# Cross-attention on eight cores: input chunks of the third and fourth batch loaded and split one group sooner

### What is the reference?

```
x: (32, 512, 640) f32, ctx: (32, 77, 1024) f32      20 heads of 32
q = x @ to_q_w;  k = ctx @ to_k_w;  v = ctx @ to_v_w
p = softmax(q k^T / sqrt(32)) per head
out = merge(p v) @ to_out_w + to_out_b + x
```

### What was edited?

The load of chunk 4 of the third batch (b = 2) moves from group 5 to group 4, beside chunk 3; the five chunks of the fourth batch move from groups 6 to 10 to groups 5 to 9. `X_HIGH_LAST` and `X_LOW` are made from `X_LOAD` by the lines shown, so high and low parts move by a group as well. Amounts of work stay as they are.

```diff
 X_PARTS = ((0, 1), (2, 3), (4,))
-X_LOAD = {2: [(2, 0)], 3: [(2, 1), (2, 2)], 4: [(2, 3)], 5: [(2, 4)]}
-X_LOAD.update({CC + 1 + c: [(3, c)] for c in range(CC)})
+X_LOAD = {2: [(2, 0)], 3: [(2, 1), (2, 2)], 4: [(2, 3), (2, 4)]}
+X_LOAD.update({CC + c: [(3, c)] for c in range(CC)})
 X_HIGH_FIRST = {3: [(1, 4)]}
 X_HIGH_LAST = {1: [(1, 0), (1, 1)], 2: [(1, 2), (1, 3)]}
 X_HIGH_LAST.update({p + 1: chunks for p, chunks in X_LOAD.items()})
 X_LOW = {2: [(1, 0), (1, 1)], 3: [(1, 2), (1, 3), (1, 4)]}
 X_LOW.update({p + 2: chunks for p, chunks in X_LOAD.items()})
```

### What does the profiler show before the change?

How to read it: one execution, slowest core, us unless ns; L and a number is a source line. 1 busy time by engine, 2 the same in 40 slices (tenths; PEclk the granted TensorE clock), 3 DMA queues, 4 the chain that set the end, 5 groups by cost and what they waited for, 6 DMA issues and landing times.

```text
span 236.6 us, 4932 instructions; the slowest of 8 cores (234.4 to 236.6 us)
## 1 busy us (share of the span) xinstructions
PE 223.0 (94%) x1646; PEld 172.4 (73%) x1646; DVE 152.6 (64%) x332; ACT 156.6 (66%) x748; POOL 96.2 (41%) x143
## 2 busy tenths in 40 slices
PE   2999999999999879979999999899999999999984
PEld 2999889987868546656776866667867767767752
DVE  1677715586787695694886775756756757766315
ACT  4566759689968876775965966837747747648110
POOL 2000068565755441553636535516336245265100
PEclk9998899999999999999999999999999999999999
DMA  6999992454429968276464663654546546646415
GB/s 150 297 319 329 321 318 92 117 133 120 109 72 228 259 170 255 53 239 204 144 192 134 215 188 121 177 136 133 136 125 185 122 126 182 151 137 177 122 58 222
DMA packets 17721, 41.24 MB, mean 174 GB/s; under 512 B 2592, under 2 KB 3360, under 8 KB 17696
## 3 DMA queue, kind: packets, MB, share of 16 engines
q1 hardware_dynamic: 13952, 29.52, 44.8%
q0 software_dynamic: 3232, 10.49, 14.7%
q10 hardware_dynamic: 512, 0.92, 1.1%
HBM read 18.96 MB, written 5.24 MB: 102 GB/s over the span
## 4 chain that ended last, share of the span: by engine, by line
PE 87%; DVE 4%; DMA 3%; ACT 2%; issue 2%; ACTq 0%
PE bank L691 28%; PE bank L735 25%; PE bank L707 9%; PE bank L722 8%; PE bank L627 8%; PE bank L660 8%; DMA probs_t<-turned 2%; DMA chunks_raw<-kc 2%; DVE x_raw L574 1%; ACT probs L457 1%; DVE neg_max L538 1%; DVE x_split L533 1%; DVE o_t L563 0%; DVE wo_split L528 0%; ACTq L292 0%
## 5 line engine op out<-in xcount | busy, mean ns | idle before, releaser
L457 ACT ACTIVATE probs<-bank,neg_max 128x77 f32<-128x77 f32 x320 | 99.8, 362 | 20.1 <-DVE neg_max L538 20.1
L371 POOL TENSOR_TENSOR probs<-probs,rsum 128x308 f32<-128x308 f32 x80 | 60.4, 756 | 94.7 <-DVE rsum L544 94.3
L457 ACT ACTIVATION_READ_ACCUMULATOR probs<-bank,neg_max 128x1 f32 x320 | 77.8, 243 | 0.0
L691 PE MATMUL bank<-x_split,wq_split 128*128 128x512 f32 x300 | 74.7, 400 | 2.5 <-DVE x_split L533 2.5
L552 DVE STREAM_TRANSPOSE turned<-probs 128x384 f32<-128x384 f32 x80 | 55.1, 693 | 27.7 <-POOL probs L371 27.7
L735 PE MATMUL bank<-o_t,wo_split 128*128 128x512 f32 x300 | 71.5, 392 | 0.0
L691 PEld LDWEIGHTS bank<-x_split,wq_split 128*128 128x128 f32 x300 | 55.5, 190 | 17.2 <-DVE x_split L533 3.8
L735 PEld LDWEIGHTS bank<-o_t,wo_split 128*128 128x128 f32 x300 | 55.8, 188 | 13.7 <-issue 1.7
L538 DVE TENSOR_REDUCE neg_max<-bank 128x4 f32<-128x308 f32 x80 | 32.6, 470 | 19.7 <-PE bank L707 19.7
L473 ACT ACTIVATE o_t<-bank 128x512 fp32r<-128x512 f32 x20 | 12.2, 612 | 33.6 <-PE bank L722 33.6
L707 PEld LDWEIGHTS bank<-keys,queries 32*128 32x128 f32 x640 | 19.7, 186 | 14.1 <-issue 12.6
(11 more groups left out here) (33 smaller groups left out, 115.8 us busy)
## 6 DMA issues: line engine op xcount, KB each, us to landing
probs_t<-turned SPq DMA_DIRECT2D x78, 192.0 KB, 3.4
tile_out<-x POOLq DMA_DIRECT2D x15, 256.0 KB, 3.2
out<-tile_out POOLq DMA_DIRECT2D x15, 256.0 KB, 2.4
chunks_raw<-kc SPq DMA_DIRECT2D x8, 474.0 KB, 8.1
chunks_raw<-qx SPq DMA_DIRECT2D x5, 576.0 KB, 8.3
x_raw<-x POOLq DMA_DIRECT2D x10, 256.0 KB, 3.1
wo_raw<-wo SPq DMA_DIRECT2D x5, 320.0 KB, 6.5
v_raw_a<-wva SPq DMA_DIRECT2D x4, 384.0 KB, 10.9
```

The costliest lines, as they stand in the source:

```text
L371: nc.gpsimd.tensor_tensor(tiles_of(h), tiles_of(h), rsum[:, n % 2, h, :].unsqueeze(2).to_broadcast([P, QT, N_TXT]), ALU.mult).then_inc(pro ...
L457: last = nc.scalar.activation(tiles_of(h)[:, t, :], bank(h)[:, t * N_TXT:(t + 1) * N_TXT], ACT.Exp, bias=neg_max[:, n % 2, h, t:t + 1], ac ...
L691: last = nc.tensor.matmul(bank_of("Q", n), wq_s[:, w, c, g * P:(g + 1) * P], x_s[:, b % 2, a, c, :], start=c == 0 and i == 0, stop=c == CC ...
```

### What were the times without the change?

| | |
|---|---|
| time, median of 2 runs | 240.25 us (238.67 and 241.84) |
| profiled execution: its time / span of the slowest core | 238.43 us / 236.6 us (cores 234.4 to 236.6) |
| PE busy | 223.0 us, 94% of the span |
| ACT, DVE, POOL busy | 156.6, 152.6, 96.2 us |
| mean granted TensorE clock | 0.987 of full speed |
| chain that ended last | PE 87%, DVE 4%, DMA 3%, ACT 2%, issue 2% |

### What was predicted before the run?

The prediction took TensorE to set the pace, busy without a gap except two waits for VectorE. From 240.25 us, -2.5 + 0.5 = -2.0 us gave 238.2 us, lowered to 237.5 us; range 235.5 to 239.8 us.

### Faster or slower?

The edit saved 1.0% of the run time.

The changed kernel takes 238.34 us (median of 43 runs) beside 240.42 us before (42 runs), 2.1 us less. In some executions the cores of a die show a lower granted clock or the time is over 1.5% above the fastest; the ratios and mean spans in this text leave such executions out. The ratio is 0.990, 95% interval 0.988 to 0.993, which is 2.4 us. The profiled execution of the changed kernel took 236.37 us, its slowest core 234.6 us.

What follows compares the result with a forecast made beforehand.

Steps and rivals of the forecast that it cites:

- The last step down by 0.7 us: Whole kernel: from 238.2 us down to 237.5 us, since the profiled execution took 238.43 and the faster run 238.67 us.
- the subtraction can't be earlier than about 4 us into its group: VectorE, groups 7 and 12: the late subtraction comes behind the maxima and a reciprocal of the same group.
- The term of 2.5 us: Query projections of groups 7 and 12: TensorE's waits of 1.51 and 1.00 us for VectorE should vanish whole.
- nothing downstream takes it back: Behind the removed waits: TensorE stays full and moves of probabilities have slack, so the 2.5 us should stay gained.
- The give-back of 0.5 us in group 5: Chunk 4's load, now in group 4, delays values TensorE waits for: 1.0 us at worst, some 0.5 us in the mean.
- The slow case of the prediction: Chunk 4 lands after 86.7 us, ScalarE's in-order copy holds up group 6's exponentials: 241.8 us; slower by over 2% 0.02.
- the sum came near: Whole kernel: -2.5 + 0.5 = -2.0 us, from 240.25 us to 238.2 us.

### Why was the prediction right, and which of its terms were off?

The prediction was that two waits of TensorE, both for VectorE's late subtraction that completes the last input chunk of a batch, lie on the path that sets the end, and that the change removes them. It forecast 2.5 us gained and 0.5 us given back at the values of group 5, 238.2 us by that sum, and then took 237.5 us because the faster executions lay lower. Measured were 238.34 us, within its range, and a ratio of 0.990, 2.4 us less than before. The last step down by 0.7 us was not borne out.

**Main cause: the two waits were on the path, and moving the two subtractions out of their groups removed them.** The waits of 1.51 us (group 7) and 1.00 us (group 12) stood on every core before and on none after. With the two subtractions alone put ahead of the maxima, and all loads left in place, the time from the scores of group 6 to those of group 13 fell from 66.64 to 66.72 us on the eight cores to 63.56 us on all of them, the mean span of the cores by 2.9 ± 0.3 us and the time to 0.992 of before (0.988 to 0.995); the whole change, timed again on another chip, gave 2.6 ± 0.5 us and 0.990. With the same two put some 2 us later, the waits grew by 4.1 us and the mean span by 7.3 us. What counts is when VectorE finishes, not when the data is loaded. The prediction said that the subtraction can't be earlier than about 4 us into its group. That holds only for the order of VectorE's list: put first, it was done before the projection began.

**The term of 2.5 us was too small: the waits cost 3.1 to 3.2 us.** The chain of the kernel before shows it on core 6, where L707 is the scores and L722 the sum over values. Group 7 with the wait, from its scores to the next sum over values, group 8 without one, and group 12 with its wait:

```profile
99.24 1.10 PE bank L707 x32
...
109.17 1.00 PE bank L722 x8
110.17 1.06 PE bank L707 x32
...
118.25 1.00 PE bank L722 x8
...
146.49 1.10 PE bank L707 x32
...
155.89 0.99 PE bank L722 x8
```

Group 7 takes 109.17 - 99.24 = 9.93 us and group 8 takes 8.08 us, a difference of 1.85 us for a wait that is listed with 1.51 us. Group 12 takes 155.89 - 146.49 = 9.40 us, 1.32 us more for 1.00 us. Each stall costs some 0.3 us beyond its listed idle time; over all eight cores the two waits together cost 3.1 us. The rows show where it lies: fifteen projection matmuls in one run are listed with 3.69 us, but what follows them starts 3.53 us behind their start, so the end of one run overlaps the start of the next. With the stall the twelve and the three are listed with 3.01 and 0.98 us, and what follows starts 5.34 us behind, 1.81 us later. With the fourth batch's half of the change alone, which removes the 1.00 us, the mean span fell by 1.5 ± 0.4 us, in line with 1.32 us, and the time from the scores of group 6 to those of group 13 by 1.3 us.

**The step "nothing downstream takes it back" failed.** It held that the moves of probabilities have slack. The slack of group 6's move was used up from two sides. VectorE now makes two subtractions in the middle of group 6 (1.77 us) where it made one (0.66 us), ahead of the transpositions, so the move is issued 9.9 us behind the scores of group 6 and not 8.9 us. And TensorE, without the stall in group 7, asks for the result 17.2 us behind these scores and not 19.0 us. The new wait was 0.21 us in one profile of the changed kernel and 0.48 us in another, in the mean of eight cores. With the second subtraction put behind the transpositions the move was issued at 8.9 us and no core waited; nor did one where both stalls were gone but nothing had been added ahead of the move. So the later issue is what the wait needs. With a third load in the stretch of full DMA engines the wait was 0.83 us at the same 9.9 us, so something else sets its size as well; what, stays open.

**The give-back of 0.5 us in group 5 was not found.** The prediction expected the load of chunk 4 to delay the values in a stretch of full DMA engines. With one load of x in group 4 the mean wait there was 0.66 to 0.73 us in four profiles, with two loads 0.43, 0.51, 0.63 and 1.52 us, with three loads 0.43 us in one. The Trainium skill says ("DMA: Bandwidth & Descriptors", section "Issuing engines are not separate DMA queues") that transfers started by ScalarE, SyncE or GpSimd run on the same 16 DMA engines and interleave. By that the load shares their time; these profiles show no delay that grows with the number of loads, against a scatter of 0 to 3.1 us from core to core.

**The slow case of the prediction did not arise.** It was that the load of chunk 4 lands too late for ScalarE's copy and holds up group 6. In the changed kernel both loads had landed on every core before that copy: on core 7, the latest, by 85.9 us, and the copies began at 86.92 us. TensorE had no wait for ScalarE there, so ScalarE's second copy cost nothing either.

**That the sum came near is in part luck.** 3.2 us (not 2.5 us) less 0.2 to 0.5 us in group 8 (not 0.5 us in group 5) is 2.7 to 3.0 us; 2.6 ± 0.5 us were measured as mean span and 2.4 us as time. The forecast was 2.0 us. Its give-back has about the right size, but it stands at another wait and has another cause.

**What stays open.** With the third batch's half alone the 1.51 us were gone and the median span was 1.0 us shorter, yet the time was 1.005 of before (1.000 to 1.009). The time is that of the slowest core, and 15 of 72 core spans had a mean clock below 0.995, beside 17 of 208 before. Why that kernel has more of them was not settled. The halves do add up where they act: from the scores of group 6 to those of group 13 they gain 1.4 us (with a new wait of 0.31 us in it) and 1.3 us, the whole change 2.9 us (with one of 0.21 us).

### To carry to other kernels

Where an engine at 94% of the span waits for one late producer, read how long its stage takes with the wait and without it, and take the difference rather than the listed idle time. Before moving loads, look at whether the producer's instruction can just go ahead of its neighbours: here the order of VectorE's list alone gave the gain of the whole change. When a stall goes away, everything that had been in time only thanks to it is due earlier, so check the next transfer's slack against both the removed wait and any work newly put ahead of its issue.

### What did the hardware show?

A short stall of TensorE can cost more behind it than in itself. Behind waits of 1.47 us (at 106.86 us), 1.90 us (at 84.59 us) and 1.94 us (at 108.07 us) on single cores of three kernels the granted clock fell to between 0.50 and 0.55 in the lowest of the 2 us windows, which is the lower of its two levels, 1.2 GHz for 2.4 GHz; a dip of 0.92, 0.50 and 0.72 in three such windows costs 1.7 us. It doesn't follow every such wait. The clock stayed at 1.00 behind 2.34 us on core 6 of the kernel before. With the subtractions put later it stayed there behind 3.08 to 3.09 us in group 7 of four cores and behind 3.54 to 3.55 us in group 12 of two. The Trainium skill ("TensorE: Matmul & The Clock Gate", section "What's actually happening") says that an idle TensorE falls back to half the rate. The level agrees with the granted clock of 0.50; in these rows the fall came when TensorE was at work again. In the profiles with a dip the slowest core was in each case one that had it, so the measured time, which is the slowest core's, is set in part by falls of the clock that come on single cores and not in every execution. A gain of 1 us is read more surely from the mean span of all cores, or from the time between two marks on TensorE around the change.
